# A new order of steps in a two-block attention kernel, with two PSUM banks for turned scores and three for the scores of the maxima

### Which function is being tuned?

```python
def block0(x, context):                  # x 8x256x160, context 8x512x96
    h1 = ln(x, n1_g, n1_b)
    x = attn(h1, h1, q1, k1, v1, o1_w, o1_b, heads=20) + x          # SELF, 8 columns a head
    h2 = ln(x, n2_g, n2_b)
    x = attn(h2, context, q2, k2, v2, o2_w, o2_b, heads=20) + x     # CROSS
    h3 = ln(x, n3_g, n3_b)
    a, g = split(h3 @ ff_w1 + ff_b1)
    return (a * gelu(g)) @ ff_w2 + ff_b2 + x

def block1(x, context):                  # 8 heads of 20 columns
    enc, ca = context[:, :508], context[:, 508:]
    hs = mha(x @ Wq, enc @ Wk, enc @ Wv)                            # TEXT
    ca_q1 = einsum('btc,th->bch', ca, Wq_ca)[:, indices, :]
    ca_hs1 = mha(ca_q1, x, x)                                       # CAM
    ca_hs2 = mha(ca_hs1 @ Wq, ca @ Wk_ca, ca @ Wv_ca)               # cam2
    return (hs + ca_hs2) @ Wout + b_out + x
```

### Which lines change?

The two constants trade one bank. The positions of nearly all steps are replaced by a table `AT`. The chunks' fills are placed backwards from their deadlines. After sorting, `settled` moves a step that empties a `misc` bank ahead of a step of its engine that needs a later product of TensorE. The lead-in has new positions; weights and their clearing are split into smaller groups with semaphores of their own; the addition of the first bias stands after slot 2.

```diff
-ST_BANKS = 3
-MX_BANKS = 2
+ST_BANKS = 2
+MX_BANKS = 3
...
+CLOSE = 0.8
+AT = {
+    "pv": 5.7,
+    "evt": 2.4,
+    "evc": 0.3,
+    "mx": 0.5,
...
         for b in range(B):
-            self.before_self(b, 20 * b - 48.8)
-            self.context(b, 20 * b + 10)
+            self.before_self(b, 20 * b - AT["self"] if b > 1 else (-40, -30.2)[b])
+            self.context(b, 20 * b - AT["context"] if b else -33)
...
-        self.sp.append((-33, ("weights",)))
+        self.sp.append((-39, ("weights", 0)))
+        self.sp.append((-12, ("weights", 1)))
...
+        for engine, empties in ((self.act, "A"), (self.dve, "D")):
+            engine[:] = self.settled(engine, empties)
...
+    def settled(self, engine, empties):
+        at = {step: i for i, step in enumerate(self.pe)}
+        banked = [s for s in self.pe if s[0] in EMPTIED_BY and not (s[0] == "ff2" and s[2] == 0)]
+        again = {s: at[banked[m + MISC_BANKS]] if m + MISC_BANKS < len(banked) else len(at) for m, s in enumerate(banked)}
+        due = [s for s in engine if s[0] in ("hi", "rest") or s in again]
+        due.sort(key=lambda s: again[self.made_by(s)])
+        done, order = set(), []
+        for step in engine:
+            seen = at.get(self.made_by(step), -1)
+            while due and again[self.made_by(due[0])] <= seen:
+                first = due.pop(0)
+                if first not in done:
+                    done.add(first)
+                    order.append(first)
+            if step not in done:
+                done.add(step)
+                order.append(step)
+        return order
...
-        until = None
+        ends, steps, latest = {}, {}, None
+        for c in reversed(range(len(self.chunks))):
+            f, b, groups = self.chunks[c]
+            end = self.first_slot[f.name, b] + GH * f.pairs * groups[0] - LEAD
+            ends[c] = end if latest is None else min(end, latest)
+            steps[c] = 1 if ends[c] == end else CLOSE
+            latest = ends[c] - steps[c] * f.fills * len(groups)
...
-                at = since + (j - j % f.tiles + 0.5) * (end - since) / len(parts)
+                at = since + steps[c] * (j - j % f.tiles) + AT["mx"]
...
-        self.pool.append((at + 10.5, ("bias", k, b)))
+        self.pool.append((max(at + AT["bias"], b + 2), ("bias", k, b)))
...
-                    act.wait_ge(w_in, 16 * N_LATE)
-                    act.wait_ge(cleared, CLEARED_NO["kctx"])
...
+                    if args[0] == "ctx":
+                        act.wait_ge(w_ctx, 16 * N_CTX)
+                        lay(w_kctx[0:CD, 0:D], "k2", 0, CROSS, laid_ctx)
```

More of the change, by code:

```diff
@@ L102 @@
 REST_RING = 2
-CLEARED = ("hT0", "qk", "v1", "hT1", "q2", "Wq", "kctx", "hT2", "ctxT", "cakv", "v2", "Wv", "oT0", "oT1", "o1", "o2", "Wout", "ff1")
-CLEARED_AT = {"hT0": -60, "qk": -60, "v1": -60, "hT1": -46, "q2": -45, "Wq": -44.8, "kctx": -44.6}
+CLOSE = 0.8
[4 more added lines that the diff above has]
+    "mx": 0.5,
+    "mx_read": 1,
+    "NM_dve": 1.6,
+    "MT_pe": 2.5,
+    "MT_act": 3.5,
+    "MD_sp": 3.5,
+    "ln": 5,
+    "rstd": 4,
+    "norm": 3,
+    "bias": 10.5,
+    "lnT": 1,
+    "hi": 1.5,
+    "rest": 2.3,
+    "low": 3,
+    "store": 6,
+    "plain": 1.3,
+    "qk0": 3.2,
+    "qk1": 5.4,
+    "v": 8.3,
+    "rows_self": 37,
+    "rows_self_by": 1.2,
+    "self": 54.8,
+    "context": 10,
+    "kctx": 12.5,
+    "kctx_by": 2.8,
+    "camq": 2.3,
+    "cakv": 5.5,
+    "rows_cross": 56,
+    "rows_cross0": 39,
+    "rows_cross_by": 2,
+    "vctx": 12,
+    "vctx_by": 3.8,
+    "outT": 6.5,
+    "out": 8.7,
+    "lnT1": 15.5,
+    "q": 19.6,
+    "outTc": 6.5,
+    "outc": 8.7,
+    "lnT2": 15.5,
+    "ffg": 17.5,
+    "ffg_by": 2.4,
+    "ffa": 24.9,
+    "ffa_by": -0.99,
+    "gelu": 24.3,
+    "gate": 31,
+    "ff2": 34.5,
+    "ff2_by": 1,
+    "xT": 40,
+    "qt": 42.5,
+    "rows_cam": 36,
+    "rows_text0": 28.5,
+    "rows_text1": 20.8,
+    "rows_text2": 20.9,
+    "loadkv": 3.5,
+    "cv": 13.5,
+    "vtext": 3,
+    "vtext_by": 2,
+    "cam2T": 14.6,
+    "cam2q": 16,
+    "cam2_0": 19,
+    "cam2_1": 20.7,
+    "cam2_2": 22.2,
+    "cam2_3": 22.7,
+    "cam2_4": 23.7,
+    "cam2_5": 25.3,
+    "hsumT": 8.3,
+    "fin": 13.7,
+}
+CLEARED = ("hT0", "qk", "v1", "kctx", "cakv", "ctxT0", "hT1", "q2", "Wq", "o1", "o2", "Wout", "ff1", "ctxT1", "v2", "Wv", "hT2", "ctxT2", "oT0", "oT1")
+CLEARED_AT = dict(zip(CLEARED, (-60, -60, -60, -44, -43.9, -43.8, -43.7, -43.6, -43.5, -43.4, -43.3, -43.2, -34.9, -31, -30.9, -30.8, -30.7, -30.6, -25, -24.9)))
 CLEARED_NO = {name: i + 1 for i, name in enumerate(CLEARED)}
@@ L134, in __init__ @@
             self.last_blocks(b, self.first_slot["cam", b])
-        self.dve.append((-43.5, ("ident_bf",)))
+        self.dve.append((-21, ("ident_bf",)))
+        self.act.append((-34, ("lay", "ctx")))
+        self.act.append((-22, ("lay", "late")))
         for i, name in enumerate(CLEARED):
-            self.dve.append((CLEARED_AT.get(name, -39.5 + 0.7 * i), ("clear", name)))
-        self.sp.append((-33, ("weights",)))
+            self.dve.append((CLEARED_AT[name], ("clear", name)))
+        self.sp.append((-39, ("weights", 0)))
+        self.sp.append((-12, ("weights", 1)))
         for i in range(2):
-            self.dve.append((-49 + 10 * i, ("vones", i)))
+            self.dve.append(((-38, -34.8)[i], ("vones", i)))
         for i in range(ROWS_RING):
-            self.pool.append((-60 + 12 * i, ("kones", i)))
+            self.pool.append(((-60, -42, -18)[i], ("kones", i)))
         for i in range(2):
@@ L148, in __init__, with made_by @@
             engine[:] = [step for _, step in engine]
+        for engine, empties in ((self.act, "A"), (self.dve, "D")):
+            engine[:] = self.settled(engine, empties)
+    def made_by(self, step):
+        kind, args = step[0], step[1:]
+        if kind in ("hi", "rest"):
+            return args
+        if kind == "exp":
+            u, k = args
+            return "ST", u, k - k % self.units[u][0].tiles
+        if kind == "EVC":
+            f, b, _ = self.runs[args[0]]
+            return "PV", self.last_unit[f.name, b]
+        if kind == "gelu":
+            return "ffg", args[0], 2
+        if kind == "cam2":
+            return "cam2q", args[0]
+        return step
+    def settled(self, engine, empties):
[16 more added lines that the diff above has]
+        return order
     def attention(self):
@@ L163, in attention @@
         for c, (f, b, groups) in enumerate(self.chunks):
[L164 to L167, removed]
+            end, parts = ends[c], [key for key in self.fills if key[0] == c]
+            since = end - steps[c] * len(parts)
             for j, key in enumerate(parts):
-                at = since + (j - j % f.tiles + 0.5) * (end - since) / len(parts)
+                at = since + steps[c] * (j - j % f.tiles) + AT["mx"]
@@ L204, in before_self @@
         self.norm(0, b, at)
[L205 to L208, removed]
+        self.split(at + (AT["qk0"] if b > 1 else 3.2), "qk", b, 0)
+        self.split(at + (AT["qk1"] if b > 1 else 5.4), "qk", b, 1)
+        self.plain(at + (AT["v"] if b > 1 else 9.3), "v", b)
+        self.rows(SELF, b, 20 * b - AT["rows_self"] if b > 1 else (-28.4, -18.5)[b], AT["rows_self_by"] if b > 1 else 0.3)
     def context(self, b, at):
@@ L213, in context @@
         for o in range(3):
[L214 to L217, removed]
+            self.split(at + (AT["kctx"] + AT["kctx_by"] * o if b else 12.5 + 2.6 * o), "kctx", b, o)
+        self.split(at + (AT["camq"] if b else 2.3), "camq", b)
+        self.plain(at + (AT["cakv"] if b else 9), "cakv", b)
+        self.sp.append((at + (AT["cakv"] + 2 if b else 11), ("storekv", b)))
@@ L218, in context @@
         begin = self.first_slot["cross", b]
-        self.rows(CROSS, b, begin - 48, 2)
+        self.rows(CROSS, b, begin - (AT["rows_cross"] if b else AT["rows_cross0"]), AT["rows_cross_by"] if b else 1)
         for o in range(2):
-            self.plain(begin - 12 + 2 * o, "vctx", "cross", b, o)
+            self.plain(begin - (AT["vctx"] if b else 22) + AT["vctx_by"] * o, "vctx", "cross", b, o)
     def after_self(self, b, end):
-        self.plain(end + 6.5, "outT", "self", b)
-        self.plain(end + 8.7, "out", 0, b)
@@ L226, in after_self @@
-        self.norm(1, b, end + 15.5)
-        self.split(end + 17.8, "q", b)
+        self.plain(end + AT["outT"], "outT", "self", b)
+        self.plain(end + AT["out"], "out", 0, b)
+        self.norm(1, b, end + AT["lnT1"])
+        self.split(end + AT["q"], "q", b)
     def after_cross(self, b, end):
-        self.plain(end + 6.5, "outT", "cross", b)
-        self.plain(end + 8.7, "out", 1, b)
-        self.norm(2, b, end + 15.5)
+        self.plain(end + AT["outTc"], "outT", "cross", b)
+        self.plain(end + AT["outc"], "out", 1, b)
@@ L233, in after_cross @@
+        self.norm(2, b, end + AT["lnT2"])
         for o in range(3):
[L234 to L238, removed]
```

(133 more changed lines are left out.)

71 lines of the change are left out of this document (35 added, 36 removed).

### Where does the old version spend its time?

The page is one execution under the profiler, slowest core; times in us unless marked ns, Lnnn a source line. Parts: engine busy times, 40 slices in busy tenths (PEclk is TensorE's granted clock), DMA queues, the critical chain, the costliest instruction groups (busy, mean ns, idle before and its releaser), DMA issues.

```text
span 980.1 us, 17755 instructions
## 1 busy us (share of the span) xinstructions
PE 787.8 (80%) x6664; PEld 439.5 (45%) x6664; DVE 585.1 (60%) x1223; ACT 527.7 (54%) x1068; POOL 261.9 (27%) x292
## 2 busy tenths in 40 slices
PE   3068888888758888988888888888888998888896
PEld 2034444444323332454544454545455665555464
DVE  5245665666537776557574747474726657666772
ACT  2015555655435565556666575757575655444554
POOL 4033445554313330112121211212222331111111
PEclk9556999999879997879999999999999999898999
DMA  2523323332241312111020202120142323333400
GB/s 69 117 79 84 99 70 108 113 100 72 69 115 38 101 52 72 31 31 52 12 68 6 53 29 52 31 52 1 50 119 72 109 68 99 103 105 113 116 29 15
DMA packets 65741, 67.97 MB, mean 69 GB/s; under 512 B 16084, under 2 KB 59736, under 8 KB 63928
## 3 DMA queue, kind: packets, MB, share of 16 engines
q1 hardware_dynamic: 65128, 66.53, 24.7%
q10 hardware_dynamic: 528, 0.31, 0.1%
HBM read 46.61 MB, written 19.78 MB: 68 GB/s over the span
## 4 chain that ended last, share of the span: by engine, by line
PE 62%; DVE 16%; issue 9%; ACT 5%; DMA 4%; POOL 2%; SPq 1%; POOLq 0%; DVEq 0%; ACTq 0%
PE o_bank L871 14%; PE mx_bank L817 10%; DVE neg_max L1110 10%; PE st_bank L846 8%; PE misc L757 8%; PE misc L654 4%; ACT probs L1034 3%; PE misc L661 3%; PE misc L680 3%; PE misc L765 3%; PE misc L712 3%; DVE rest L1086 3%; DMA qc_rows<-mT 2%; PE misc L734 2%; PE misc L647 2%
## 5 line engine op out<-in xcount | busy, mean ns | idle before, releaser
L1110 DVE TENSOR_REDUCE neg_max<-mx_bank 128x1 f32<-128x512 f32 (+3 forms) x640 | 411.4, 682 | 295.4 <-PE mx_bank L817 293.9
L1034 ACT ACTIVATE probs<-st_bank 128x512 f32<-128x512 f32 (+1 forms) x672 | 360.7, 573 | 259.8 <-PE st_bank L846 259.0
L817 PE MATMUL mx_bank<-k_rows,q_rows 48*128 48x256 bf16 (+2 forms) x768 | 183.4, 360 | 65.2 <-DVE neg_max L1110 51.7
L871 PE MATMUL o_bank<-probs,v_rows 128*32 128x256 f32 (+2 forms) x2688 | 186.6, 394 | 3.0 <-ACT probs L1034 2.1
L846 PE MATMUL st_bank<-q_rows,k_rows 50*128 50x256 bf16 (+1 forms) x1216 | 150.6, 282 | 17.2 <-ACT probs L1034 15.2
L817 PEld LDWEIGHTS mx_bank<-k_rows,q_rows 48*128 48x128 bf16 (+1 forms) x768 | 49.7, 98 | 156.0 <-DVE neg_max L1110 99.6
L871 PEld LDWEIGHTS o_bank<-probs,v_rows 128*32 128x32 f32 (+1 forms) x2688 | 78.0, 113 | 66.4 <-issue 33.5
L846 PEld LDWEIGHTS st_bank<-q_rows,k_rows 50*128 50x128 bf16 (+1 forms) x1216 | 60.2, 98 | 105.6 <-issue 54.5
L757 PE MATMUL misc<-hT,w_ff 128*128 128x256 f32 x320 | 77.1, 388 | 4.9 <-ACT hT L927 4.2
L757 PEld LDWEIGHTS misc<-hT,w_ff 128*128 128x128 f32 x320 | 58.3, 190 | 18.2 <-ACT hT L927 6.0
L1247 POOL CAST qk_parts<-rest 128x512 bf16<-128x512 f32 (+2 forms) x24 | 12.9, 536 | 179.0 <-DVE rest L1086 179.0
(11 more groups left out here) (129 smaller groups left out, 964.2 us busy)
## 6 DMA issues: line engine op xcount, KB each, us to landing
ctx_scr<-ff_buf SPq DMA_DIRECT2D x16, 384.0 KB, 2.6
k_rows<-ctx_scr SPq DMA_DIRECT2D x16, 240.0 KB
k_rows<-ctx_scr SPq DMA_DIRECT2D x24, 160.0 KB
kc_rows<-xT_scr SPq DMA_DIRECT2D x48, 80.0 KB
k_rows<-ctx_scr SPq DMA_DIRECT2D x8, 480.0 KB
qk_parts<-cakv_scr SPq DMA_DIRECT2D x8, 480.0 KB, 4.0
qk_scr<-qk_parts SPq DMA_DIRECT2D x16, 192.0 KB, 2.2
k_rows<-ctx_scr SPq DMA_DIRECT2D x8, 320.0 KB
```

Of the source, the lines that this page charges most:

```text
L817: last = nc.tensor.matmul(mx_bank[no % MX_BANKS][0:n_q, r * f.nk:(r + 1) * f.nk], q_of(f, b)[row:row + f.rows, slot, q0:q0 + n_q], k_of(f, ...
L871: last = nc.tensor.matmul(o_bank[HW * k:HW * (k + 1), half_of * f.nq:(half_of + 1) * f.nq], v_tile(f, b, kt, ks, GH * g + k), probs[0:ks, ...
L1034: nc.scalar.activation(probs[:, u % P_RING, k, 0:2 * f.nq], bank[:, 0:2 * f.nq], ACT.Exp, scale=f.scale).then_inc(exp_done, 1)
L1110: nc.vector.tensor_reduce(neg_max[c % 2][0:f.n_q, col:col + f.per_bank], mx_bank[no % MX_BANKS][0:f.n_q, 0:f.per_bank * f.nk].rearrange("p ...
```

### How long did it take before?

| | |
|---|---|
| median of the timed runs | 978.66 us |
| the profiled execution, its span | 981.94 us, 980.1 us |
| TensorE (PE) busy | 787.8 us, 80% |
| VectorE (DVE) busy | 585.1 us, 60% |
| ScalarE (ACT) busy | 527.7 us, 54% |
| GpSimd (POOL) busy | 261.9 us, 27% |
| chain that ended last | PE 62%, DVE 16%, issue 9%, ACT 5%, DMA 4% |

### What happened to the run time?

Faster: a run takes 8.3% less time than it did.

The changed kernel took 897.72 us (median of four runs, 894.41 to 900.01) against 978.95 us; the ratio is 0.9173 (95% interval 0.9129 to 0.9216). The profiled execution took 898.17 us, its span is 895.8 us, 84.3 us less than before.

What follows compares the result with a forecast made beforehand. TensorE, busy 80% of the span, was taken to set the pace. From 978.7 us, minus 35 (lead-in), minus 40 (order and third maxima bank), plus 25 (turned scores' bank) gave 929; predicted 928 us, range 885 to 966.

Steps and rivals of the forecast that it cites:

- Lead-in, forecast 35 us: First 100 us, some 52 us of TensorE idle: moving the first bias addition, with earlier projections, gives back about 35 us.
- The step that put it down to GpSimd's wait of 28.4 us for a weight: Lead-in: GpSimd waits 28.4 us for late weights before the first bias addition; the second batch's normalisation stands behind it.
- The even order, forecast 40 us together with the third bank: Steady stretches: spread order and third maxima bank take back 40 us from TensorE's 51.7 us wait for VectorE and other waits.
- The turned scores' bank, forecast as a loss of 25 us: SELF and CROSS, 240 pairs: losing the spare bank starts each next pair 0.54 us later, 130 us at most; charged 25 us.
- That the next pair would wait for both exponentials: Turned scores: a pair of heads takes both banks, so the next starts after both exponentials, 0.54 us later.
- The strongest way to slower: Half of 240 pairs pay 0.54 us (65 us), third maxima bank returns nothing: 1009 us; slower by over 1%, chance 0.06.

### Why was the prediction right in direction, and which terms were mis-sized?

The forecast was 928 us (885 to 966), from a gain of 35 us in the lead-in (up to the end of the first batch's SELF), 40 us from an even order of steps and a third bank for the maxima, and a loss of 25 us on the bank of the turned scores, of which ScalarE takes the exponentials. The kernel takes 897.72 us, 81 us less than before where 50 were forecast. The errors of the terms offset each other in part, which helped the number into its range: the lead-in gave 11 us less than forecast, while SELF, CROSS and CAM/TEXT gave 61.9 us together where 15 net were forecast.

**The main cause is the new order of steps, not the banks.** With the new order and the old banks the kernel took 880.06 us, 97 us less than before (976.73 in those runs). The trade of banks alone, in the old order, gave 962.22 us. The part of the order that weighs most is the even placement of the fills (the matmuls that write plain scores for the maxima), backwards from their deadlines: with the old placement put back in the changed kernel it took 940.95 us, so 43 of the 81 us hang on it. It acts mainly in SELF, which takes 235.3 us with the old placement and 210.7 with the new. This is not 43 us over the kernel before: with the other new positions but old fills and old banks SELF took 245.8 us, longer than the 234.0 before, so part of the 43 us makes good what the other positions lose there. That kernel, with the other positions alone, took 930.08 us, 49 less than before (979.09 in those runs). The loads of TEXT's rows, moved alone in the kernel before, earned 16 us (963.18 us; 8 to 24 by the interval).

**Lead-in, forecast 35 us: right in kind, too large.** The end of the first batch's SELF came 23.8 us earlier (110.56 to 86.75 us). The step that put it down to GpSimd's wait of 28.4 us for a weight, with the second normalisation behind it, failed as a price: with only that addition moved, the kernel gained 4.4 us (972.33 against 976.73, ratio 0.9968, 0.9933 to 1.0002). The first key rows were not there yet: TensorE then waited 16.5 us for them in the lead-in, where it had not waited for them before. The new lead-in as a whole, in which the weights and rows are issued in another order too, earned the 23.8 us (17 to 24 by other traces: the old steps of the lead-in ended at 106.8 us in one more trace, the new ones at 90.2 us with the old banks). Which of its parts did, beside the addition, was not tried.

**The even order, forecast 40 us together with the third bank: mis-sized by half.** SELF, CROSS and CAM/TEXT became 23.3, 16.6 and 22.0 us shorter, 61.9 together, the banks' loss already taken off; with the old banks it is 22.9, 29.7 and 26.6, 79.3 us. The forecast named TensorE's waits for VectorE, the reader of the maxima (51.7 us), and left the other waits without a price. Three things were not in it.
- Bunched fills leave other stretches without any, and there the projections wait for their two banks one after another, and TensorE slows down. With the old placement in the changed kernel TensorE waited 2.00 us for a bank in a SELF batch; the granted clock was 1.00 (2.4 GHz) during the wait and 0.50 (1.2 GHz) just behind it, 0.77 on the mean of two fifths of the batch. Four matmuls took 1.97 us there and 1.08 us in the changed kernel, whose clock was 1.00 in that batch. The Trainium skill, "TensorE: Matmul & The Clock Gate", section "HAM oscillation", says that TensorE falls to half its clock when waits, there for DMA, interrupt it; the trace agrees for a wait for a bank, with these 1.97 and 1.08 us. Of the 41.1 us that the old placement adds to the span, 24.0 are longer busy time and 17.1 idle time.
- The small write of CAM's maxima stood behind a load of TEXT's keys, 5.66 us on the chain in one batch and 10.2% of the chain of CAM and TEXT. With these loads moved alone the stage fell from 219.8 to 206.2 us, which is 13.6 of its 22.0 us. The Trainium skill, "DMA: Bandwidth & Descriptors", section "Queues, rings and completion order", says that each engine consumes a queue's descriptors in order; the trace agrees, as the same write has no share of that stage's chain once it is issued before the load, in the changed kernel or with the loads moved alone.
- One batch of SELF waited 11.9 us for its key rows before; in the changed kernel no batch after the first does. That this is the earlier issue of the rows was not tried by itself.

**The turned scores' bank, forecast as a loss of 25 us: too small a loss, and the third bank's return was a large term of its own.** That the next pair would wait for both exponentials is what the timeline shows, and TensorE's wait for them rose from 15.2 to 67.3 us. But the third bank also lets a pair of fills run side by side: four matmuls take 0.38 us together, and two alone 0.39. Between the changed kernel with old banks and with new ones the maxima's wait and busy time fall by 50.3 us, the turned scores' rise by 54.9, and the time rises from 880.06 to 897.72 us; the rest of that rise is not accounted for. On the kernel before, the same trade earned 13 to 15 us (962.22 against 976.73 us).

Two stages make the signs differ. In SELF the trade earns 7 to 11 us in the old order, 10.5 us in the changed kernel with the old placement of the fills, and 0.4 us with the new one: a third bank helps where the fills come in bunches. In CROSS it is not the fills: the trade costs 13.1 us in the changed kernel (376.05 against 389.16) and 19.8 us there with the old placement, but nothing in the old order. With two banks TensorE waited 28.0 us in CROSS for the reader of the maxima in the old order and 10.3 us in the new, so there is less for a third bank to give back, while the wait for the exponentials rises by about as much in both (38.0 and 37.2 us). Which of the other new positions does that was not tried.

**The strongest way to slower** was that the exponentials' wait would cost 65 us and the third bank return nothing. The wait's size was near that (52 us more), but the third bank returned nearly as much.

What stays open: which property of the new placement of fills counts, the even rate or the earlier deadlines, as both came together; what it would earn in the old order, which was not tried; which of the other positions shortened CROSS; and what moving the steps that empty a `misc` bank (the two that the projections share) ahead is worth, which no run takes out by itself.

### What carries over to other kernels?

A change that renames a bank and moves every step has to be split before it is judged: here the part named first cost 15 to 18 us and the order earned 97. What a bank is worth depends on the order around it: the same trade earned 13 to 15 us in the other order. Work that can be placed freely, like the fills, is worth spreading at an even rate between work that waits for banks: here a gap cost TensorE the gap and then clock as well. A small write on which the next product hangs should be issued ahead of the large loads of the same queue; and a long wait seen at the start is worth only the time until the next thing that is not there yet.

### What did the runs show of the hardware that was not expected?

Two half-height matmuls in separate bands of rows run side by side: a pair's four took 0.38 us, and two of one band alone 0.39. A missing second bank therefore costs twice, as a wait and as lost overlap, and the lost overlap shows as busy time (183.4 us with two banks, 154.9 with three, in the same order of steps). And a 3 KB write behind a load of keys took 5.66 us from its issue until it released TensorE, which waited 3.84 us for it.
